# Transformer layer on one core: the maxima's cast on ScalarE, mean*rstd on GpSimd, one x load for two, four scratch writes for six, and the maxima transfers ahead of the stack loads

## The edit

- ScalarE, not VectorE, casts the maxima to bf16; VectorE's subtraction of the cast comes later in its slot.
- The shift of both norms, -mean*rstd, was one VectorE instruction; it is now a product by -1 and a product by rstd on GpSimd, right around rstd.
- x is kept in eight buffers and read again for the residual; the second load is gone.
- The parts are laid out so that four writes make the twelve planes; the bytes are the same.
- The four maxima transfers are issued between the scratch writes and the stack loads, no longer behind the loads.

```diff
-PLANES = ((0, 3, 1, 0), (7, 12, 2, 3), (3, 5, 1, 1), (8, 11, 2, 4), (5, 6, 1, 2), (6, 7, 1, 5))
+PLANES = ((slice(0, 10, 9), slice(0, 5, 4)), (slice(2, 12, 9), slice(0, 5, 4)), (slice(1, 11, 9), slice(1, 6, 4)),
+          (slice(3, 9), slice(0, 6)))
...
-        x_in = sb("x_in", [128, R, TILES, D])
-        x_res = sb("x_res", [128, R, TILES, D])
+        x_in = sb("x_in", [128, X, TILES, D])        # X = 8
...
 # SyncE
                     sp.wait_ge(part3, n.count(1, 1))
-                    for first, last, step, of in PLANES:
-                        sp.dma_start(scratch[n.r, first:last:step, :, :].rearrange("t p n -> p t n"),
-                                     parts[:, n.r, of:of + 1, :].broadcast_to([128, len(range(first, last, step)), N])
+                    for planes, of in PLANES:
+                        sp.dma_start(scratch[n.r, planes, :, :].rearrange("t p n -> p t n"), parts[:, n.r, of, :]
                                      ).then_inc(s_scr[n.r], 16)
+                n = b + 1
+                if n.here:
+                    sp.wait_ge(max_ready, n.count(1, 1))
+                    for part in range(2):
+                        for c in range(2):
+                            rows = slice(SROWS + part, 128, 64)
+                            sp.dma_start(q_st[rows, n.w, 4 * c:4 * c + 4, :].rearrange("p a n -> p (a n)"),
+                                         nmax_t[32 * c:32 * c + 32, n.r, part, :]).then_inc(s_mrow[n.r], 16)
                 n = b + 3
                 if n.here:
                     sp.wait_ge(s_scr[n.r], n.turn(16 * len(PLANES), 16 * len(PLANES)))
...
-                n = b + 1
-                if n.here:
-                    sp.wait_ge(max_ready, n.count(1, 1))
-                    for part in range(2):
-                        for c in range(2):
-                            rows = slice(SROWS + part, 128, 64)
-                            sp.dma_start(q_st[rows, n.w, 4 * c:4 * c + 4, :].rearrange("p a n -> p (a n)"),
-                                         nmax_t[32 * c:32 * c + 32, n.r, part, :]).then_inc(s_mrow[n.r], 16)
-                n = b + 1
-                if n.here:
-                    if n.after(R):
-                        sp.wait_ge(z1_ready, n.count(1, 1 - R))
-                    sp.dma_start(x_res[:, n.r, :, :], x_v[n.c]).then_inc(s_xres[n.r], 16)
...
 # ScalarE, between the last exponential of b-1 and the first of b
+                    act.wait_ge(s_used, n.count(UNITS, UNITS))
+                    if n.after(1):
+                        act.wait_ge(max_turned, n.count(1, 0))
+                    nc.scalar.activation(nmax_p[:, 0, :], nmax[:, n.r, :], ACT.Copy).then_inc(max_part, 1)
...
 # VectorE: shift_of(0) after M(b + 1, 7), shift_of(1) after M(b + 2, 2) and the cast go
-                    nc.vector.tensor_copy(nmax_p[:, 0, :], nmax[:, n.r, :]).then_inc(max_part, 1)
                 Q(b - 2, 2)
...
                 Q(b - 2, 3)
+                Q(b - 2, 4)
+                M(b + 2, 0)
                 n = b + 1
                 if n.here:
                     dve.wait_ge(max_part, n.count(1, 1))
                     nc.vector.tensor_tensor(nmax_p[:, 1, :], nmax[:, n.r, :], nmax_p[:, 0, :],
                                             ALU.subtract).then_inc(max_split, 1)
-                Q(b - 2, 4)
-                M(b + 2, 0)
...
 # GpSimd, once for each norm
+                    minus_mean(0, n, mv1, nmean1, x1_ready)      # nmean = mean * (-1)
                     pool.wait_ge(veps1, n.count(1, 1))
                     if n.after(1):
                         pool.wait_ge(x1_ready, n.count(1, 0))
                     nc.gpsimd.tensor_tensor(rstd[:, 0, :], veps[:, 0, :], minus_half[:, :], ALU.pow).then_inc(rstd1, 1)
+                    shift_of(0, n, nmean1, rstd1, shift1)        # shift = nmean * rstd
```

More of the change, by code:

```diff
@@ L29 @@
 W = 4
+X = 8
 LEAD, LAG = 6, 4
@@ L95, in __init__ @@
     def __init__(self, c):
-        self.c, self.r, self.w = c, c % R, c % W
+        self.c, self.r, self.w, self.x = c, c % R, c % W, c % X
     def __add__(self, k):
@@ L152, in layer_kernel @@
         minus_half = sb("minus_half", [128, TILES])
-        x_in = sb("x_in", [128, R, TILES, D])
-        x_res = sb("x_res", [128, R, TILES, D])
+        minus_one = sb("minus_one", [128, TILES])
+        x_in = sb("x_in", [128, X, TILES, D])
         x_t = sb("x_t", [128, R, N])
@@ L180, in layer_kernel @@
         rstd = sb("rstd", [128, 2, TILES])
+        nmean = sb("nmean", [128, 2, TILES])
         shift = sb("shift", [128, 2, TILES])
@@ L212, in layer_kernel @@
         s_xin = [sem(f"x_loaded{i}") for i in range(R)]
-        s_xres = [sem(f"residual_loaded{i}") for i in range(R)]
         s_swap = [sem(f"partners_swapped{i}") for i in range(R)]
@@ L235, in layer_kernel @@
         z1_ready, stats1, mv1, veps1, rstd1 = (sem(n) for n in ("z1_ready", "stats1", "mv1", "veps1", "rstd1_ready"))
-        shift1, x1_ready, x1b_ready = (sem(n) for n in ("shift1_ready", "x1_ready", "x1b_ready"))
+        nmean1, shift1, x1_ready, x1b_ready = (
+            sem(n) for n in ("minus_mean1_ready", "shift1_ready", "x1_ready", "x1b_ready"))
         qmax_r, qsc_r, qrs_r, qy_r, qe_r, qnm_r, qt_r, qr_r, xd_ready = (
@@ L241, in layer_kernel @@
         xd_turned, xd_t_ready, f_made = (sem(n) for n in ("xd_turned", "xd_t_ready", "f_made"))
-        z2_ready, stats2, mv2, veps2, rstd2, shift2, y_ready = (
-            sem(n) for n in ("z2_ready", "stats2", "mv2", "veps2", "rstd2_ready", "shift2_ready", "y_ready"))
+        z2_ready, stats2, mv2, veps2, rstd2, nmean2, shift2, y_ready = (
+            sem(n) for n in ("z2_ready", "stats2", "mv2", "veps2", "rstd2_ready", "minus_mean2_ready",
+                             "shift2_ready", "y_ready"))
         x_v = x.rearrange("b (t p) d -> b p t d", p=128)
@@ L320, in slot @@
                         sp.wait_ge(x_turned, n.count(1, 1 - R))
-                    sp.dma_start(x_in[:, n.r, :, :], x_v[n.c]).then_inc(s_xin[n.r], 16)
+                    if n.after(X):
+                        sp.wait_ge(z1_ready, n.count(1, 1 - X))
+                    sp.dma_start(x_in[:, n.x, :, :], x_v[n.c]).then_inc(s_xin[n.r], 16)
                 n = b + 5
@@ L492, in slot @@
                     for t in range(TILES):
-                        m = nc.tensor.transpose(ps_a[:, 128 * t:128 * t + 128], x_in[:, n.r, t, :], ident)
+                        m = nc.tensor.transpose(ps_a[:, 128 * t:128 * t + 128], x_in[:, n.x, t, :], ident)
                     m.then_inc(x_turned, 1)
@@ L606, in slot @@
                     last_gone(act, s_scr, n, len(PLANES))
-                    nc.scalar.activation(parts[:, n.r, 0:4:3, :], rot[:, :, :], ACT.Copy).then_inc(part1, 1)
+                    nc.scalar.activation(parts[:, n.r, 0:5:4, :], rot[:, :, :], ACT.Copy).then_inc(part1, 1)
                 n = b - 4
@@ L648, in slot @@
                     last_gone(act, s_scr, n, len(PLANES))
-                    nc.scalar.activation(parts[:, n.r, 1:5:3, :], rest[:, :, :], ACT.Copy).then_inc(part2, 1)
+                    nc.scalar.activation(parts[:, n.r, 1:6:4, :], rest[:, :, :], ACT.Copy).then_inc(part2, 1)
                 E(b - 1, 9)
+                n = b + 1
+                if n.here:
+                    act.wait_ge(s_used, n.count(UNITS, UNITS))
+                    if n.after(1):
+                        act.wait_ge(max_turned, n.count(1, 0))
+                    nc.scalar.activation(nmax_p[:, 0, :], nmax[:, n.r, :], ACT.Copy).then_inc(max_part, 1)
                 E(b, 0)
@@ L716, in _ @@
             step(*(ts(r, r, PI_BELOW, -PI_BELOW, ALU.min, ALU.max) for r in red))
+            nc.vector.memset(minus_one[:, :], -1.0)
             nc.vector.memset(minus_half[:, :], -0.5).then_inc(angles_ready, 1)
@@ L780, in plus_eps @@
                 nc.vector.tensor_scalar(veps[:, ln, :], mv[:, ln, :, 1], EPS, None, ALU.add).then_inc(eps_done, 1)
-            def shift_of(ln, shift_done):
-                nc.vector.scalar_tensor_tensor(shift[:, ln, :], mv[:, ln, :, 0], -1.0, rstd[:, ln, :], ALU.mult,
-                                               ALU.mult).then_inc(shift_done, 1)
             def M(n, *ks):
@@ L846, in slot @@
                 M(b + 1, 7)
[L847 to L852, removed]
                 M(b + 1, 8)
@@ L911, in slot @@
                 M(b + 2, 2)
[L912 to L915, removed]
                 M(b + 2, 3)
@@ L919, in slot @@
                     dve.wait_ge(y_made, n.count(1, 1))
-                    arrived(dve, s_xres, n, 1)
+                    arrived(dve, s_xin, n, 1)
                     if n.after(1):
@@ L923, in slot @@
                     nc.vector.tensor_tensor(z1[:, :, :], ps_o[:, 0:N].rearrange("q (t d) -> q t d", t=TILES),
-                                            x_res[:, n.r, :, :], ALU.add).then_inc(z1_ready, 1)
+                                            x_in[:, n.x, :, :], ALU.add).then_inc(z1_ready, 1)
                 M(b + 2, 4)
```

(15 more changed lines are left out.)

## The program it belongs to

```python
def layer(x, w_qkv, w_o, log_scale, weight, bias):
    q, k, v = heads(x @ w_qkv)                       # 16 heads of 8
    q, k = rotate(q, theta), rotate(k, theta)        # theta = pos * inv_freq * exp(log_scale)
    scores = einsum('bhqd,bhkd->bhqk', q, k) / sqrt(8)
    attn = softmax(where(causal, scores, -inf))
    x = layernorm(x + merge(einsum('bhqk,bhkd->bhqd', attn, v)) @ w_o)
    xd, wd = mx_quantize(x), mx_quantize(weight)     # scale per block of 32, nearest 6-bit value
    return layernorm(x + xd @ wd.T + bias)
```

## The kernel as it stood

| | before |
|---|---|
| median time | 566.87 us |
| profiled execution, its own time | 571.29 us |
| its span | 569.5 us |
| busy: PE / DVE / ACT / POOL | 432.4 / 453.1 / 363.7 / 341.1 us |
| granted TensorE clock, mean | 0.91 |
| DMA: moved, share of 16 engines on the main queue | 74.03 MB, 59.7% |
| DVE shift (mean*rstd), 64 instructions | 39.5 us, mean 617 ns |
| DVE cast of the maxima, 32 instructions | 30.4 us, mean 950 ns |
| ACT exponentials into probs_x, 256 instructions | 150.8 us, mean 594 ns |
| POOL rstd, 32 + 32 instructions | 22.4 + 28.2 us, mean 701 and 880 ns |

### Its profile

One profiled execution on the slowest core, in us unless ns is written; L12 is line 12 of the kernel. 1 busy time (PEld: TensorE's weight loads), 2 busy tenths in 40 slices (PEclk: granted clock), 3 DMA queues, 4 the chain that ended last, 5 costly groups with the idle time before them and its releaser, 6 DMA issues. The chain is left out here.

```text
span 569.5 us, 22590 instructions
## 1 busy us (share of the span) xinstructions
PE 432.4 (76%) x8771; PEld 299.3 (53%) x8771; DVE 453.1 (80%) x1297; ACT 363.7 (64%) x778; POOL 341.1 (60%) x361
## 2 busy tenths in 40 slices
PE   2348869777787878788778788789878878788861
PEld 1235556555555655555555556556555555565541
DVE  5626586989898998989689798988979979879443
ACT  3223575767767667767577586775757766667652
POOL 6654355667666666667576666766666665523352
PEclk9999997989989899989799798997979978999785
DMA  3289776577775776766855767776685676560000
GB/s 96 71 173 174 166 153 146 125 158 148 158 154 118 153 152 140 161 142 136 165 135 123 160 135 147 150 155 134 141 157 124 144 160 124 106 132 22 22 18 21
DMA packets 95834, 74.03 MB, mean 130 GB/s; under 512 B 11120, under 2 KB 85360, under 8 KB 95728
## 3 DMA queue, kind: packets, MB, share of 16 engines
q1 hardware_dynamic: 95728, 72.58, 59.7%
HBM read 34.28 MB, written 29.36 MB: 112 GB/s over the span
## 5 line engine op out<-in xcount | busy, mean ns | idle before, releaser
L580 ACT ACTIVATE probs_x<-ps_t 128x512 f32<-128x512 f32 x256 | 150.8, 594 | 55.3 <-PE ps_t L388 53.0
L350 PE MATMUL ps_s<-qk_st 48*64 48x128 bf16 (+3 forms) x2048 | 137.3, 252 | 56.4 <-DMA qk_st<-nmax_t 29.2
L373 PE MATMUL ps_t<-qk_st 50*64 50x128 bf16 (+3 forms) x2048 | 135.1, 247 | 0.2
L350 PEld LDWEIGHTS ps_s<-qk_st 48*64 48x64 bf16 x2048 | 75.0, 114 | 107.1 <-issue 37.5
L436 PE MATMUL ps_v<-probs_x,v_st 128*32 128x256 f32 (+2 forms) x1536 | 90.5, 342 | 25.0 <-ACT probs_x L580 23.1
L801 DVE TENSOR_REDUCE nmax<-ps_s 128x2 f32<-128x512 f32 x128 | 85.6, 678 | 5.1 <-PE ps_s L365 5.1
L388 PE MATMUL ps_t<-mask_t,ident_b 64*64 64x256 bf16 (+1 forms) x640 | 84.8, 263 | 3.0 <-issue 2.9
L365 PE MATMUL ps_s<-mask_s,ident_b 64*64 64x256 bf16 (+1 forms) x640 | 86.5, 269 | 0.0
L805 DVE TENSOR_REDUCE nmax<-ps_s 128x2 f32<-128x384 f32 x128 | 70.4, 550 | 3.7 <-PE ps_s L365 2.6
L373 PEld LDWEIGHTS ps_t<-qk_st 50*64 50x64 bf16 x2048 | 72.1, 111 | 2.4 <-issue 1.0
L436 PEld LDWEIGHTS ps_v<-probs_x,v_st 128*32 128x32 f32 x1536 | 46.1, 118 | 49.1 <-ACT probs_x L580 28.4
(11 more groups left out here) (96 smaller groups left out, 1013.6 us busy)
## 6 DMA issues: line engine op xcount, KB each, us to landing
qk_st<-scratch SPq DMA_DIRECT2D x64, 384.0 KB, 6.0
scratch<-parts SPq DMA_DIRECT2D x64, 192.0 KB, 2.5
qk_b<-qk_a SPq DMA_DIRECT2D x64, 128.0 KB, 3.1
scratch<-parts SPq DMA_DIRECT2D x64, 128.0 KB, 2.3
x_in<-in_L_attn_x SPq DMA_DIRECT2D x32, 128.0 KB, 5.2
scratch<-parts SPq DMA_DIRECT2D x64, 64.0 KB, 1.9
x_res<-in_L_attn_x SPq DMA_DIRECT2D x32, 128.0 KB, 5.1
out<-y_out SPq DMA_DIRECT2D x32, 128.0 KB, 2.9
```

Of the source, the lines that this page charges most:

```text
L350: nc.tensor.matmul(bank[64 * c:64 * c + 64, col:col + w], q_st[rows, n.w, 4 * c + a, KB * b:KB * b + KB], k_st[rows, n.w, 4 * c + a, 0:w], ...
L373: nc.tensor.matmul(bank[64 * c:64 * c + 64, col:col + w], k_st[rows, n.w, 4 * c + a, KB * b:KB * b + KB], q_st[rows, n.w, 4 * c + a, KB * ...
L580: nc.scalar.activation(probs_of(n, k), ps_t[k % len(ps_t)][:, :], ACT.Exp, scale=1.0 / math.sqrt(DH)).then_inc(probs_ready, 1)
```

## A guess before measuring

No engine full; TensorE's first unit stalls behind VectorE's maxima and stack transfers, 1.7 us per slot. VectorE alone gives about 1.5, transfers less; between the two 1.1 us over 32 slots, 35 us: 532 us, 8 in 10 between 511 and 552.

## On the chip

Slower: a run takes 1.6% more time than it did.

| | before | after |
|---|---|---|
| median of the runs | 567.83 us (4 runs) | 575.86 us (4 runs, 572.05 to 580.13) |
| ratio, 95% interval | | 1.0155 [1.0106, 1.0204]: slower |
| profiled execution, its own time / span | 571.29 / 569.5 us | 572.05 / 570.3 us |
| busy PE / DVE / ACT / POOL | 432.4 / 453.1 / 363.7 / 341.1 us | 424.7 / 414.5 / 366.2 / 365.6 us |
| DMA moved | 74.03 MB | 69.83 MB |

The profiled execution after the change is the fastest of its four runs, and that of before is its slowest, so the two traces lie closer together than the medians. In the middle of these two executions a slot even takes 15.66 us after and 15.81 before. So this pair shows not how much was lost but where the waits moved; the loss is read from the medians, about 8 us or 0.25 us in each of 32 slots.

What follows compares the result with a forecast made beforehand.

Steps and rivals of the forecast that it cites:

- the ring: Loop from first unit to maxima to stack loads to next first unit; predicted to stay at about 14.3 us.
- a gain of 0.6 us and more: Stack loads behind the maxima transfers: predicted to begin at about 263.8 instead of 264.38, 0.6 us sooner.
- VectorE alone would give about 1.5 us per slot: VectorE's slot work: shift and cast leave it, about half the cast returning as waiting; gain about 1.5 us per slot.
- the stall that the prediction shared between VectorE's maxima (19.8 us) and the transfers (21.8 us): TensorE's first unit of a slot: waits behind VectorE's maxima and stack transfers, together 1.7 us per slot.
- The rival mechanism of the prediction: Stack loads held by maxima 1.5 us later: first unit waits 0.3 us more per slot, about 577 us; slower: 0.04.
- the dropped x load and the two saved writes: DMA queues: x load takes 128 KB per slot off; two fewer writes save about 1.4 us issue, unless maxima come last.

## Review

### Why the prediction was wrong

The prediction said 532 us, and the kernel took 575.86: slower by 1.55% [1.06, 2.04] where I forecast faster with a chance of 0.93.

**The main cause is the new order of the transfers.** All transfers are issued in order by one queue. With the maxima transfers in front of the stack loads, the loads wait in the queue for maxima that are made only after the first units of the same slot, and the next slot's first unit waits for the loads. That closes a ring across slots: first unit, maxima, four issues, stack loads, next first unit. TensorE waited 64.6 us for the stack loads between 100 and 484 us, 25 times. With the order put back and all else of the change kept the kernel took 559.64 us (ratio to before 0.9907); with the order alone changed in the kernel before it took 571.54 (1.0134). The first pair gives 1.0155/0.9907 = 1.025 for the order, more than the whole loss. With the queue's wait for the maxima kept and just the four issues behind the loads it took 556.56 us: what costs is that the four issues, 2.25 us, stand inside the ring. With them the ring is 15.66 us and sets the slot; without them it would be 13.4, and other waits set the slot, at 15.2 to 15.35 us in the traces.

**The step that failed first: the ring was seen, but priced at 14.3 us and then set aside.** The prediction worked out the loop from first unit to maxima to loads to next first unit as 14.3 us, which is under the 14.9 us per slot that its 532 us need, and took the transfers as a gain of 0.6 us and more. The loop averaged 15.6 us. Two of its terms were too small. For the loads I took the 6.0 us that the profile gives as median from issue to landing of one transfer, 6.6 us for the pair; from the first issue to the first unit's start it took 7.4 us on average, 7.63 in the slot whose loads were issued at 252.63. And from the first unit's start to the maxima ready I took 5.4 us from a single slot, in which the granted clock stayed full. In the kernel before it averaged 6.3 us; in the changed kernel it averaged 5.8, 4.7 in the 8 slots with full clock and 6.3 in the 17 others. One of these others (busy us of each engine, then the granted clock):

```profile
258.00:260.00 2.00, 0.00 (x0) 0.00 (x0) 1.91 (x7) 1.50 (x4) 1.20 (x2) 1.00 1.14 164
260.00:262.00 2.00, 1.74 (x36) 1.14 (x40) 1.97 (x7) 0.60 (x1) 2.00 (x4) 0.72 0.75 187
262.00:264.00 2.00, 2.00 (x41) 1.62 (x36) 0.98 (x3) 0.60 (x1) 1.92 (x3) 0.50 0.90 267
264.00:266.00 2.00, 2.00 (x54) 1.45 (x52) 0.75 (x3) 1.66 (x4) 1.40 (x2) 0.92 0.20 57
```

TensorE idles from 258 to 260, and from 262 to 264 the granted clock is 0.50, which is 1.2 GHz, just where the maxima are waited for. The clock does not tell the two traced executions apart: over 100 to 484 us its mean is 0.92 in the changed kernel and 0.91 in the kernel before. The three slower executions of the changed kernel had 0.893 to 0.898 over their whole span, against 0.914 in the traced one, so a part of the median's loss may come by way of the clock; this was not separated.

**The second step that failed: "VectorE alone would give about 1.5 us per slot".** It gave 0.25: with the cast on ScalarE and both shifts on GpSimd, and nothing else changed, the kernel took 558.53 us, 8 us less. Three things stood against it.

First, the stall that the prediction shared between VectorE's maxima (19.8 us) and the transfers (21.8 us), 1.7 us per slot, was counted twice. In the kernel before TensorE stood 23.6 us in front of its first units, 0.95 us per slot, and every one of these 14 stalls ended with the landing of the last maxima row. The line with VectorE's name was mostly the weight load of the same stalls.

Second, of the 69.9 us that the shift and the cast had taken, 28.7 returned in VectorE's other short instructions, and the engine's busy time fell by 28.4 only. What had made the two long was not their own work. In the kernel before 27 of 64 shifts and 25 of 32 casts took 1.0 to 1.2 us, and all of these ended within 0.05 us of the end of a GpSimd instruction of 128x512; the others took 0.26 and 0.20 us on average, and none of them lay within such an instruction. One of each long kind:

```profile
238.17 1.16 POOL L993 TENSOR_TENSOR rest<-rot,parts 128x512 f32<-128x512 f32 x1
238.24 1.11 DVE L784 SCALAR_TENSOR_TENSOR shift<-mv,rstd 128x2 f32<-128x2 f32 x1 [0.22 <-POOL rstd L985]
...
242.04 1.27 POOL L1006 TENSOR_TENSOR rot<-qk_a,cos_t 128x512 f32<-128x512 f32 x1
242.18 1.17 DVE L880 CAST nmax_p<-nmax 128x32 bf16<-128x32 f32 x1
```

In the changed kernel the addition of eps took their place. It took 0.16 us elsewhere and 1.05 beside a GpSimd product, as in 25 of 64 cases, and ended with it:

```profile
260.31 1.27 POOL L1007 TENSOR_TENSOR rot<-qk_a,cos_t 128x512 f32<-128x512 f32 x1
...
260.56 1.05 DVE L787 TENSOR_SCALAR veps<-mv 128x2 f32<-128x2 f32 x1
```

It ended at 261.61, the product at 261.58. The Trainium skill, SBUF — State Buffer, section "Who interferes with whom", says that VectorE's instructions of some forms and GpSimd's share a pair of ports, and that the one that comes second waits until the first has ended; the trace agrees with it here.

Third, TensorE has other waits close behind. With the stack loads freed of the slot's writes in the kernel before, the stalls in front of the first units went from 23.6 to 3.5 us and the time by 4.4 us only. With the loads freed the engines' moves were worth 11.1 us and not 48 (1.5 us in each of 32 slots), and TensorE then waited for the exponentials and for other maxima. Which of these sets the 550.72 us of that run was not separated.

**What held, and what was luck.** The rival mechanism of the prediction, loads held back by the maxima's path, is the one that happened; it was given 4 chances in 100. That the measured 575.86 us lies next to the 577 named for it is luck. Its condition, maxima 1.5 us later than now, was not met: they were ready 5.18 us after the first unit's scores, against 5.72 in the kernel before, and the ring's other terms did it. The maxima's rows did land early, 6.3 us before the stack loads on average where they had landed 0.75 us after them. That ended no stall, because the loads now landed last. In the old order the small transfers bore the name of a wait that was mostly for others: 12.9 of the 23.6 us in front of the first units had passed before the stack loads ahead of them had landed. The Trainium skill, DMA: Bandwidth & Descriptors, section "Queues, rings and completion order", says that each DMA engine takes the descriptors of a ring in the order of the ring; four transfers of 4 KB that land right behind loads of 768 KB agree with that.

**What the dropped x load and the two saved writes brought:** nothing that can be measured. With them, the moves and the old order the time was 559.64 us; without them 558.53.

### What to carry to other kernels

Before a transfer is moved ahead in an in-order queue, follow what its wait depends on. If it depends on the stage that the transfers behind it feed, the queue closes a ring across slots, and the ring's whole length, with every issue in it, is a floor under the slot. Price it from first issue to use, as an average over many slots and not from one, and compare it with the slot that the change is meant to reach: here 15.6 us against 14.9. Before two waits of one unit are added up, look at their start times, as one stall can stand in the trace under two names. And where an instruction is long because another engine runs beside it, count on its removal to hand part of the time to its neighbours: here 28.7 of 69.9 us in three of them alone.

### What the runs showed of the hardware

- A stall of TensorE was often followed by a lower clock. In the changed kernel it stood still for 2.1 us or more in front of every first unit; in 17 of 25 slots the granted clock then was 0.50 for a part of the way to the maxima, which took 6.3 us instead of 4.7. The stalls ahead of the two kinds of slot were alike (2.6 us on average), so their length alone does not tell which slot is slowed.
- Which transfer the profile names as the releaser depends on what landed last. In the kernel before it named the small maxima transfers, which landed 0.75 us behind 768 KB of stack loads; with the order changed alone, the same unit waited for the loads by name. The weight load of the same stall can carry a third name, VectorE's.
- Three kinds of small VectorE instructions (the shift, the cast of the maxima, the addition of eps) took 1.0 to 1.2 us where they had started beside a GpSimd instruction of 128x512, and ended with it; elsewhere they took 0.16 to 0.26 us on average.
- A 128x2 multiplication on GpSimd took 195 ns (shift, 64 times) or 290 ns (minus the mean, 64 times), against 617 ns for both in one VectorE instruction among GpSimd's work. ScalarE's 128x32 cast took 222 ns where VectorE's had taken 950.
